# Routing ranks counted in another order, and attention row sums with the summed probabilities as the stationary operand

### What does this kernel compute?

```python
x = x + rnn(layernorm(x))                       # h = tanh(Wi x + bi + Wh h + bh), 2048 steps
n = layernorm(x)
q, k   = heads(n @ Wq), heads(n @ Wk)           # 8 heads of 64
gl_v   = (n @ Ws).reshape(b, t, h, 5)           # routing of values
wv     = topk_mask(gl_v, 2) * sigmoid(gl_v)
xv     = einsum('btd,edk->btek', n, Wv)
v      = einsum('bthe,btek->bhtk', wv, xv)
probs  = softmax(q @ k.T / 8)
attn   = einsum('bhij,bhjd->bihd', probs, v)
mask_o = topk_mask((n @ Wd).reshape(b, t, h, 5), 2)
x = x + einsum('bthe,bthk,ekd->btd', mask_o, attn, Wo)
```

### Which lines change?

The row sums of a unit (the line `ones`) are made the other way round: `sum_lo` and `sum_hi`, 128 columns at a time, are the weights, and 64 columns of ones are the moving operand, so that the sums come out along the partitions. ScalarE's copy `sums_t` and its four transposes are gone, and VectorE's reciprocal reads the bank of the product, two steps earlier in the unit than before. The routing goes by groups of 4, 4, 4, 3 and 1 tiles instead of four of 4; comparisons, sigmoids and choices stand at other places among the maxima; GpSimd counts the ranks of a group after value tiles 1, 2, 3 and 5; the loads of value tiles are issued at other tiles of the token stage. The first score and the first exponential stand before the second half of the first shift.

```diff
+ROUTED = [(0, 4), (4, 8), (8, 12), (12, 15), (15, 16)]
...
-    if _u and _j == 6:
-        _what += [("columns", _u - 1), ("rows", _u - 1)]
+    if _u and _j == 6:
+        _what.append(("rows", _u - 1))
...
# loads of the value tiles
-                    if j >= 5 and j % 2:
-                        load_values((j - 5) // 2)
+                    for t in {5: (0, 1), 6: (2,), 9: (3,), 10: (4,), 14: (5,)}.get(j, ()):
+                        load_values(t)
...
# GpSimd
-                for t in range(6):
-                    if t % 2 == 0:
-                        count_ranks(2 * t)
-                    for part in range(4):
-                        values(t, part)
+                for n, ts in enumerate(((0, 1), (2,), (3,), (4, 5), ())):
+                    count_ranks(n)
+                    for t in ts:
+                        for part in range(4):
+                            values(t, part)
...
-                        if j == 0:
-                            count_ranks(12)
...
# VectorE, inverse(u)
-                    eng.wait_ge(sums_turned, u + 1)
-                    v.reciprocal(inv[:], columns_bank(u)[:].rearrange("p (i h n) -> p i h n", i=4, h=2)[:, :, :, 0]
+                    eng.wait_ge(summed_up, u + 1)
+                    v.reciprocal(inv[:], sums_bank(u)[:].rearrange("p (i h n) -> p i h n", i=4, h=2)[:, :, :, 0]
...
# VectorE, token stage (n is now a group)
                 for m in range(UNIT):
+                    if m in (4, 8):
+                        compare(m // 4)
+                    elif m == 12:
+                        compare(3)
+                        sigmoids(3)
+                        choose(2)
                     maximum(m)
-                    if m < 12 and m % 4 == 0:
-                        sigmoids(m)
-                    elif m < 12 and m % 4 == 1:
-                        choose(m - 1)
-                    elif m in (3, 7):
-                        compare(m + 1)
-                compare(12)
+                    if m in (0, 4, 8):
+                        sigmoids(m // 4)
+                    elif m in (2, 7):
+                        choose(m // 4)
+                compare(4)
...
-                    if j == 8 and u:
+                    if j == 6 and u:
                         inverse(u - 1)
...
-                    if g == 4:
-                        sigmoids(12)
-                    elif g == 8:
-                        choose(12)
+                    if g == 2:
+                        sigmoids(4)
+                    elif g in (4, 6):
+                        choose(g // 2 + 1)
...
# TensorE, sum_up(u)
                     for h, of in enumerate((sum_lo, sum_hi[u % 2])):
-                        ins = mm(sums_bank(u)[HALVES[h], :], ones[:], of[:], start=True, stop=True)
+                        for i in range(4):
+                            ins = mm(sums_bank(u)[:, (2 * i + h) * DH:(2 * i + h + 1) * DH], of[:, i * P:(i + 1) * P], ones[:],
+                                     start=(h == 0 and i == 0), stop=True, skip_group_check=True)
...
-                def turn_sums(u):
-                    pe.wait_ge(sums_kept, u + 1)
-                    turn(columns_bank(u), sums_t).then_inc(sums_turned, 1)
...
                 spread_shift(0, s_pair[0])
+                scores(0)
                 spread_shift(0, s_pair[1]).then_inc(shift_turned, 1)
...
# ScalarE
-                def keep_sums(u):
-                    act.wait_ge(summed_up, u + 1)
-                    if u:
-                        act.wait_ge(sums_turned, u)
-                    a(sums_t[:], sums_bank(u)[:], ACT.Copy).then_inc(sums_kept, 1)
...
+                exponential(0)
                 shift_over(0)
```

More of the change, by code:

```diff
@@ L215, in layer @@
         probs = [sb(f"probs{n}", [P, 2, CH]) for n in range(PBUF)]
-        sum_lo, sums_t = sb("sum_lo", [P, CH]), sb("sums_t", [P, CH])
+        sum_lo = sb("sum_lo", [P, CH])
         sum_hi = [sb(f"sum_hi{n}", [P, CH]) for n in range(2)]
+        sb("unused_xn", [P, CH])
         mixed_v = sb("mixed_v", [P, 2, 2, E, DH])
@@ L261, in layer @@
         s_full, exp_done, av_step, o_out = sems("s_full", "exp_done", "av_step", "o_out")
-        lo_added, hi_added, summed_up, sums_kept, sums_turned = sems("lo_added", "hi_added", "summed_up", "sums_kept", "sums_turned")
+        lo_added, hi_added, summed_up = sems("lo_added", "hi_added", "summed_up")
         inv_known, inv_ready, o_turned, o_ready = sems("inv_known", "inv_ready", "o_turned", "o_ready")
@@ L309, in sums_bank @@
         def sums_bank(u):
-            return beside("sums", u) if u < NU - 1 else s_ps[0]
-        def columns_bank(u):
-            return beside("columns", u) if u < NU - 1 else s_ps[1]
+            return beside("sums", u) if u < NU - 1 else s_ps[1]
         def rows_bank(u):
@@ L474, in norm_link, with count_ranks @@
                     pool.wait_ge(norm2_link, norm_links[0])
-                def count_ranks(j0):
-                    rk = rank[:, :, j0:j0 + 4].rearrange("p c j g e -> p c (j g) e")
+                def count_ranks(n):
+                    lo, hi = ROUTED[n]
+                    rk = rank[:, :, lo:hi].rearrange("p c j g e -> p c (j g) e")
                     for d in range(1, E):
-                        pool.wait_ge(compared, j0 + d)
+                        pool.wait_ge(compared, (E - 1) * n + d)
                         for to, operation in ((rk[:, :, :, 0:E - d], ALU.add), (rk[:, :, :, d:E], ALU.subtract)):
-                            ins = e.tensor_tensor(to, to, above[d], operation)
+                            ins = e.tensor_tensor(to, to, above[d][:, :, 0:(hi - lo) * H], operation)
                             links[0] += 1
@@ L503, in values @@
                         if p == 0:
-                            pool.wait_ge(gates_ready, n // 2 + 1)
+                            pool.wait_ge(gates_ready, next(i for i, (lo, hi) in enumerate(ROUTED) if 2 * n + 1 < hi) + 1)
                         for j in range(2):
@@ L641, in inverse @@
                     else:
-                        eng.wait_ge(gates_ready, JT // 4)
+                        eng.wait_ge(gates_ready, len(ROUTED))
                     v.tensor_tensor(chosen[:], gates[:, B + b, 4 * c:4 * c + 4, 2 * hp:2 * hp + 2, :],
@@ L699, in _, with compare, sigmoids, choose @@
                     eng.wait_ge(h_ready, 2 * (WARM + C * L))
[L701 to L706, removed]
+                def compare(n):
+                    lo, hi = ROUTED[n]
+                    eng.wait_ge(tok_out, 3 * B * hi)
+                    if n:
+                        eng.wait_ge(ranked, n)
+                    lg = logit[:, :, lo:hi].rearrange("p c j g e -> p c (j g) e")
                     for d in range(1, E):
-                        v.tensor_tensor(above[d], lg[:, :, :, d:E], lg[:, :, :, 0:E - d], ALU.is_gt).then_inc(compared, 1)
-                def sigmoids(j0):
-                    w = gates[:, 0:B, j0:j0 + 4].rearrange("p c j g e -> p c (j g e)")
+                        v.tensor_tensor(above[d][:, :, 0:(hi - lo) * H], lg[:, :, :, d:E], lg[:, :, :, 0:E - d], ALU.is_gt
+                                        ).then_inc(compared, 1)
+                def sigmoids(n):
+                    w = gates[:, 0:B, slice(*ROUTED[n])].rearrange("p c j g e -> p c (j g e)")
                     link(v.tensor_scalar(w, w, 1.0, None, ALU.add))
                     link(v.reciprocal(w, w))
-                def choose(j0):
-                    eng.wait_ge(ranked, j0 // 4 + 1)
-                    top, to = [a[:, :, j0:j0 + 4].rearrange("p c j g e -> p c (j g e)") for a in (rank, gates)]
+                def choose(n):
+                    eng.wait_ge(ranked, n + 1)
+                    top, to = [a[:, :, slice(*ROUTED[n])].rearrange("p c j g e -> p c (j g e)") for a in (rank, gates)]
                     link(v.tensor_scalar(to[:, B:], top[:, B:], SEL - 0.5, None, ALU.is_lt))
@@ L1031, in _ @@
                         maximum(m)
-                    for step in (g, g + 1):
+                    for step in (g, g + 1) if g else (1,):
                         scores(step)
@@ L1041, in _ @@
                             sum_up(of)
-                        elif what == "columns":
-                            turn_sums(of)
                         elif what == "rows":
@@ L1062, in _ @@
                     turn_acc(f)
-                turn_sums(NU - 1)
                 turn_rows(NU - 1)
@@ L1099, in seed @@
                             elif what == "sums":
-                                act.wait_ge(sums_kept, of + 1)
-                            elif what == "columns":
                                 act.wait_ge(inv_known, of + 1)
@@ L1236, in _ @@
                             keep(list(PROJECTIONS)[of])
-                        elif what == "sums":
-                            keep_sums(of)
                         elif what == "rows":
@@ L1245, in _ @@
                 outputs_over(NU - 1)
-                keep_sums(NU - 1)
```

### What does the profiler show before the change?

How to read it: one execution, slowest core, us unless ns; L and a number is a source line. 1 busy time by engine, 2 the same in 40 slices (tenths; PEclk the granted TensorE clock), 3 DMA queues, 4 the chain that set the end, 5 groups by cost and what they waited for, 6 DMA issues and landing times.

```text
span 1604.6 us, 23741 instructions
## 1 busy us (share of the span) xinstructions
PE 1525.5 (95%) x7633; PEld 642.9 (40%) x7633; DVE 1044.2 (65%) x1377; ACT 1230.7 (77%) x1551; POOL 1314.0 (82%) x1200
## 2 busy tenths in 40 slices
PE   6989969999999999999999999999999999999997
PEld 5985433333333333333333333333333333333333
DVE  7106447777777777777777776676666677787632
ACT  3324627788888888888888888888888888898883
POOL 1006665989999999999999998888888889998766
PEclk9997979999999999999999999999999999999999
DMA  3005320101111111111111121110211111100112
GB/s 135 0 1 128 106 91 1 40 9 31 30 37 30 31 30 37 30 31 30 37 47 47 47 68 52 52 51 21 81 51 28 37 33 30 31 14 14 34 40 60
DMA packets 79686, 68.39 MB, mean 43 GB/s; under 512 B 34832, under 2 KB 74832, under 8 KB 79056
## 3 DMA queue, kind: packets, MB, share of 16 engines
q1 hardware_dynamic: 79568, 66.94, 14.8%
HBM read 50.55 MB, written 16.37 MB: 42 GB/s over the span
## 4 chain that ended last, share of the span: by engine, by line
PE 79%; ACT 10%; issue 4%; DVE 3%; POOL 3%; DMA 1%; ACTq 0%; SPq 0%; POOLq 0%; DVEq 0%
PE av L830 28%; PE s_ps L818 19%; PE mx_ps L797 9%; ACT probs L1089 9%; PE s_ps L781 7%; PE s_ps L911 3%; PE s_ps L922 3%; PE s_ps L884 2%; PE s_ps L838 2%; PE s_ps L844 2%; PE s_ps L989 2%; DVE tops L602 1%; PE s_ps L870 1%; POOL rank L482 1%; PE mx_ps L884 1%
## 5 line engine op out<-in xcount | busy, mean ns | idle before, releaser
L602 DVE TENSOR_REDUCE tops<-mx_ps 128x2 f32<-128x1024 f32 x512 | 625.1, 1221 | 334.3 <-PE mx_ps L797 331.3
L562 POOL TENSOR_TENSOR sum_hi<-sum_hi,probs 128x512 f32<-128x512 f32 x448 | 572.1, 1277 | 99.1 <-ACT probs L1089 86.4
L1089 ACT ACTIVATE probs<-s_ps 128x1024 f32<-128x1024 f32 x512 | 497.2, 1022 | 154.5 <-PE s_ps L818 94.7
L1117 ACT ACTIVATE s_ps<-shift_t 128x1024 f32<-128x1024 f32 x510 | 515.2, 1024 | 44.9 <-DVE y L651 21.0
L830 PE MATMUL av<-probs,v_sb 128*64 128x512 f32 x2048 | 492.1, 601 | 0.3 <-POOL v_sb L522 0.3
L818 PE MATMUL s_ps<-q_s,k_s 64*128 64x512 f32 x2048 | 490.6, 597 | 1.3 <-ACT s_ps L1117 1.3
L797 PE MATMUL mx_ps<-k_hi,q_hi 64*128 64x512 f32 x1024 | 294.7, 572 | 24.6 <-DVE tops L602 23.6
L630 DVE TENSOR_TENSOR sum_ps<-probs,sum_ps 128x512 f32<-128x512 f32 x416 | 287.2, 690 | 35.5 <-ACT probs L1089 16.1
L818 PEld LDWEIGHTS s_ps<-q_s,k_s 64*128 64x128 f32 x2048 | 180.6, 186 | 157.1 <-ACT s_ps L1117 111.3
L797 PEld LDWEIGHTS mx_ps<-k_hi,q_hi 64*128 64x128 f32 x1024 | 95.9, 184 | 343.8 <-DVE tops L602 233.6
L830 PEld LDWEIGHTS av<-probs,v_sb 128*64 128x64 f32 x2048 | 132.7, 136 | 250.3 <-issue 235.5
(11 more groups left out here) (120 smaller groups left out, 1143.0 us busy)
## 6 DMA issues: line engine op xcount, KB each, us to landing
xv_c<-xv_dram SPq DMA_DIRECT2D x64, 320.0 KB, 3.1
shift_t<-shift_dram SPq DMA_DIRECT2D x29, 512.0 KB, 5.1
xv_dram<-tok_sb SPq DMA_DIRECT2D x32, 160.0 KB, 1.8
x_sb<-x SPq DMA_DIRECT2D x4, 1024.0 KB, 7.5
x_dram<-x_sb SPq DMA_DIRECT2D x8, 512.0 KB, 5.7
x<-x_dram SPq DMA_DIRECT2D x32, 128.0 KB, 2.3
out<-y SPq DMA_DIRECT2D x64, 64.0 KB, 2.1
acc_dram<-acc SPq DMA_DIRECT2D x4, 640.0 KB, 3.5
```

The lines of the kernel that those rows point to most:

```text
L562: e.tensor_tensor(a, a0, x, ALU.add).then_inc(hi_added, 1)
L602: v.tensor_reduce(tops[:, u % 2, i, c, :], mx_ps[:], AX.X, ALU.max).then_inc(mx_free, 1)
L1089: a(probs[g % PBUF][:], s_pair[pair_of(g)][:], ACT.Exp, scale=SCALE).then_inc(exp_done, 2)
L1117: a(s_pair[pair_of(g)][:], shift_t[u % 2][:].bitcast(F32), ACT.Copy).then_inc(seed_in, 1)
```

### How fast was the old version?

| | |
|---|---|
| time, median of 3 runs | 1607.07 us |
| profiled execution, time / span | 1606.4 / 1604.6 us |
| mean granted TensorE clock | 0.984 |
| TensorE busy (matmul) | 1525.5 us, 95% |
| TensorE busy (weight load) | 642.9 us, 40% |
| GpSimd busy | 1314.0 us, 82% |
| ScalarE busy | 1230.7 us, 77% |
| VectorE busy | 1044.2 us, 65% |
| chain that ended last | TensorE 79%, ScalarE 10%, issue 4%, VectorE 3%, GpSimd 3% |

### What was predicted before the run?

From the third unit on TensorE was taken to set the pace, with weight loads limiting the new row sums. 1607 + 11 (row sums) - 16 (routing and loop start) = 1602 us, range 1582 to 1613.

### Faster or slower?

Slower: a run takes 0.92% more time than it did.

The changed kernel takes 1621.44 us (four runs, 1620.09 to 1622.79) against 1607.03 us before: 14.4 us more, ratio 1.0092 with a 95% interval of 1.0078 to 1.0106. The profiled execution has a span of 1619.0 us against 1604.6 us, at a mean granted clock of 0.985 against 0.984, so the mean clock explains none of the difference.

The account below looks back on a forecast made before the run.

Parts of the forecast that it names:

- +11 us for the row sums: Attention loop, TensorE: new row sums less dropped transposes cost a net +0.36 us a unit, +11 us over 31 units.
- -16 us for the routing: Token stage and loop start: 10 us standing, 3 us slow clock, 3 us sigmoids, 1 us exponential, less 1 us given back.
- sixteen loads cost 1.78 us, the dropped transposes save 0.51 us, net +0.36 us a unit: TensorE in each unit: sixteen loads cost 0.87 us more than the old sums; four of eight transposes go, 0.51 us.
- 10 us of standing and 3 us of slow clock in the token stage go: Token stage: later choices and earlier rank counts remove some 10 us of VectorE and TensorE standing, and 3 us of halved clock.
- That the attention loop of the first unit would gain: Loop start: sigmoids leaving give 3 us, the earlier first exponential 1 us; GpSimd's later entry gives back 1 us.
- That ScalarE's lost copy saves nothing: Units from the third on: TensorE sets the pace, so the copy ScalarE loses (0.58 us) ends no wait.
- The strongest way to the other side: Load limit holds; GpSimd's late row sums hold back exponentials, only 5 us of routing gain remain: 1613 us; no separate chance.
- the term that was thought to be the known one: The new row sums on TensorE, forecast at net +0.36 us a unit, +11 us over 31 units.
- The case in which the loads hide and the row sums run at their stream: TensorE's row sums: units save about 0.4 us each, time near 1580 us; no separate chance given.

### Why was the prediction wrong?

The forecast was 1602 us, a clear gain, from +11 us for the row sums and -16 us for the routing. Measured were 1621.4 us. Both parts had the forecast sign. Both sizes were off, and in the same direction: +20.6 us and -6.2 us when each was tried alone.

**The main cause of the loss is the new row sums on TensorE, 20.6 us.** With only the row sums changed the kernel took 1626.8 us against 1606.2 us. A float32 matmul is two instructions in these traces, each with its own weight load, so turning the operands round makes sixteen loads of 128 columns a unit, where the old product had four loads of 64 columns and long streams behind them. The loads start 0.111 us apart whether 64 or 8 columns stream behind each. With the second head's sums left out, so half the loads, and as many columns streamed, the stretch fell from 1.93 to 1.09 us and the time to 27 us below the changed kernel's. The Trainium skill, page "TensorE: Matmul & The Clock Gate", section "LDWEIGHTS (loading the stationary operand)", gives a load's time as its columns divided by 1.2 in ns, so 107 ns for 128 columns by its formula, and says that the columns count and not the rows; the spacing of 0.111 us here agrees. That it is the columns of a load, and not a fixed time for each pair of load and matmul, rests on how long the loads of products last (136 ns for 64 columns, 192 ns for 128; those of the transposes last 141 ns for 128) and was not tried by a run.

**The step "sixteen loads cost 1.78 us, the dropped transposes save 0.51 us, net +0.36 us a unit" was mis-sized.** The limit by the loads and their spacing were right. But 16 times the spacing left out the end of the group: the first product with the values came 1.93 us after the first row-sum product, not 1.78 us. Four transposes instead of eight saved 0.43 us, not half of the 1.02 us: eight last 1.02 us and four 0.59 us, so each adds 0.11 us and 0.16 us stand once (an estimate from these two lengths). Another 0.03 us a unit is not traced to an instruction. Each is small, but they count 31 times: 0.62 us a unit and 19.2 us between the first and the last row sums, where 11 us were forecast. A difference of two terms of the size of a microsecond was taken from a rate, where it needed the distance from the first instruction of a group to the first of the next.

**The step "10 us of standing and 3 us of slow clock in the token stage go" was the larger miss.** With the routing alone changed the kernel took 1600.0 us, 6.2 us less, where all terms of the routing together were to give 16 us. VectorE's waits for the ranks (20.4 us in two waits between 180 and 235 us) did vanish. But they were not what TensorE would have saved. TensorE waits for the maxima's bank, and VectorE now reaches the next maximum late through its own work: the comparisons ahead of the ninth maximum, which cost 1.9 us before, take 5.5 us, and with the sigmoids behind them TensorE stood 1.95 us before the product of the tenth maximum and 3.78 us before that of the eleventh; before that of the fourteenth, comparisons, sigmoids and a choice cost it 3.54 us more. TensorE's waits for that bank fell only from 16.5 to 12.7 us. Of two stretches at the halved clock (four token matmuls in 3.03 us each) one stayed, and the four matmuls behind it took 2.17 us. The last token matmul came 7.4 us earlier, counted from the first maximum, but the first shift only 4.8 us earlier, where 13 us were forecast, because of the work that VectorE now does before the thirteenth maximum.

**That the attention loop of the first unit would gain was right in sign only, and one of its terms had the wrong sign.** Forecast were 3 us for the sigmoids that leave the loop and 1 us for the earlier first exponential, less 1 us given back by GpSimd. From the first shift to the first row sums the kernel went from 68.0 to 66.3 us, 1.7 us. The wait of 2.35 us behind the sigmoids was gone, and from the second group of scores on the kernel gained 4.4 us. But up to these scores it lost 2.7 us (12.3 to 15.0 us behind the first shift): the first exponential ran early, at 235.59 us, and the second only at 240.70 us. Some 1.5 us of that is the clock: from the first shift on it was granted at half (0.51) for 12.8 us, and eight projection matmuls took 3.47 us there against 1.97 us before. With eight columns behind each load of the row sums, and the same order here, they took 1.94 us and the scores stood 13.4 us behind the first shift; yet the first row sums came no earlier, 138.6 us after the first maximum against 138.7 us. The new order at the start of the loop was not tried by itself, so what it costs on its own stays open; no gain of 1 us from the early exponential is seen.

**That ScalarE's lost copy saves nothing was right.** ScalarE was 16 us less busy, and the unit grew by what TensorE's two groups grew by, 0.59 of 0.62 us.

**The strongest way to the other side was named with the wrong mechanism.** It had GpSimd's late row sums hold back exponentials. Between 180 and 300 us of the changed kernel no exponential waits for GpSimd; GpSimd itself waits for exponentials, 17.2 us between 235 and 303 us. The loss came from the term that was thought to be the known one. The case in which the loads hide and the row sums run at their stream, at 1580 us, fell too: with eight instead of 64 streamed columns behind each load the stretch stayed at 1.88 us.

### What carries over to other kernels?

When the operands of small float32 matmuls are turned round to save a copy and transposes, count the weight loads first: sixteen loads of 128 columns cost 1.9 us here, twice the 0.9 us of four loads with 512-column streams on two halves of the array. On the engine that set the time, that outweighed the four transposes and the copy that were saved. A cost that stands in every unit is measured from the start of its group to the start of the next, ends included, since a miss of 0.26 us was worth 8 us over 31 units. A long wait that a change removes is worth only what the engines behind it then get earlier: look at what the engine does next in its own order, and ask whether that work now stands where the wait stood.

### What did the runs show that was not expected?

The same comparisons on VectorE take longer beside GpSimd. In the kernel before they ran while GpSimd stood waiting for a value tile; the timeline shows it:

```profile
199.32 1.22 DVE L708 TENSOR_TENSOR above<-logit 128x512 f32<-128x512 f32 x2 [2.43 <-ACT tok_sb L1201]
...
200.46 0.44 DVE L708 TENSOR_TENSOR wh_sb<-logit 128x256 f32<-128x256 f32 x1
...
200.82 0.39 DVE L708 TENSOR_TENSOR above<-logit 128x128 f32<-128x128 f32 x1
...
202.76 2.48 POOL L506 TENSOR_TENSOR mixed_v<-xv_c,gates 128x640 f32<-128x640 f32 x2 [3.24 <-DMA xv_c<-xv_dram]
```

There the four comparisons took from 199.32 to 201.21 us, 1.9 us. After the change the choice ahead of them also releases GpSimd's next value tile, and the same four take from 196.56 to 202.11 us beside it, 5.5 us. The Trainium skill, page "SBUF — State Buffer", section "Who interferes with whom", says that VectorE and GpSimd share one pair of ports under an exclusive lock; the comparisons of 0.6 us that last 1.6 us beside GpSimd agree with it. In time the pairs partly overlap: two comparisons and two multiplications of GpSimd take 3.3 us together (196.48 to 199.82 us), where one after the other at their lengths alone they would take 1.22 + 2.48 = 3.7 us. So the earlier start of GpSimd's work made VectorE's longer by 3.6 us in this place. How much of that cost TensorE its waits of 1.95 and 3.78 us, and how much is the place of the work alone, was not tried by itself.
